# Dividing the attention shares before they are turned, and summing two heads and the skip projection in the transposed layout

**Profiler page.** The page is one execution under the profiler, slowest core; times in us unless marked ns, Lnnn a source line. Parts: engine busy times, 40 slices in busy tenths (PEclk is TensorE's granted clock), DMA queues, the critical chain, the costliest instruction groups (busy, mean ns, idle before and its releaser), DMA issues.

```text
span 702.6 us, 10909 instructions
## 1 busy us (share of the span) xinstructions
PE 610.7 (87%) x3673; PEld 514.3 (73%) x3673; DVE 399.8 (57%) x997; ACT 254.1 (36%) x452; POOL 137.7 (20%) x210
## 2 busy tenths in 40 slices
PE   3979747799979997999897999990998888999996
PEld 3938736469966996699656999990466666799995
DVE  5968697874447444766564221217448249557763
ACT  0031100576637663666211233220101600365572
POOL 2040361130000000011103555531101003112100
PEclk9989967999999998999996999996899999799999
DMA  7400000112000600010611999936000001012201
GB/s 204 150 15 0 0 1 0 45 48 73 1 1 5 189 0 0 1 61 1 223 39 46 280 355 360 339 120 178 1 0 1 0 1 45 1 48 88 90 0 36
DMA packets 42055, 53.52 MB, mean 76 GB/s; under 512 B 6693, under 2 KB 32754, under 8 KB 41897
## 3 DMA queue, kind: packets, MB, share of 16 engines
q1 hardware_dynamic: 39362, 46.45, 20.9%
q0 software_dynamic: 2400, 6.56, 2.9%
q10 hardware_dynamic: 260, 0.09, 0.1%
HBM read 48.53 MB, written 4.56 MB: 76 GB/s over the span
## 4 chain that ended last, share of the span: by engine, by line
PE 56%; issue 19%; DVE 16%; ACT 4%; DMA 2%; POOL 2%; POOLq 0%; DVEq 0%; SPq 0%; ACTq 0%
PE ps L1723 8%; PE ps L1327 7%; PE ps L1580 7%; PE ps L1589 6%; PE ps L1736 4%; PE ps L1320 4%; PE ps L1631 3%; PE ps L1471 3%; PE ps L1313 2%; PE ps L1516 2%; PE ps L1460 2%; POOL gneg L447 1%; DVE oh_src L757 1%; PE ps L1431 1%; PE ps L1302 1%
## 5 line engine op out<-in xcount | busy, mean ns | idle before, releaser
L1327 PE MATMUL ps<-oh_src,oh_dst 125*125 125x314 bf16 x425 | 64.8, 317 | 25.5 <-DVE oh_dst L759 25.5
L1327 PEld LDWEIGHTS ps<-oh_src,oh_dst 125*125 125x125 bf16 x425 | 60.8, 147 | 29.4 <-DVE oh_dst L759 14.7
L926 DVE CUSTOM_DVE_ANT_0 big<-ps,logc 125x628 f32<-125x628 f32 x60 | 48.7, 811 | 54.1 <-PE ps L1450 51.7
L1471 PE MATMUL ps<-vs,big 125*125 125x64 f32 x600 | 72.1, 267 | 0.0
L1471 PEld LDWEIGHTS ps<-vs,big 125*125 125x125 f32 x600 | 71.9, 188 | 0.0
L584 ACT ACTIVATE big<-big,gneg 125x628 f32<-125x628 f32 x60 | 49.2, 820 | 53.2 <-POOL gneg L447 53.2
L622 ACT ACTIVATE big<-ps,b_moe 128x128 f32<-128x128 f32 x100 | 28.6, 369 | 76.2 <-PE ps L1580 76.2
L1091 DVE COPY big<-ps 128x256 f32<-128x256 f32 x25 | 10.6, 424 | 71.6 <-PE ps L1589 44.1
L1460 PE MATMUL ps<-ident,big 125*125 125x125 f32 x300 | 45.8, 283 | 4.8 <-ACT big L591 4.5
L1516 PE MATMUL ps<-w_g,ident 128*128 128x512 f32 x50 | 30.9, 757 | 19.6 <-DVE ve_lny L708 15.9
L447 POOL TENSOR_TENSOR gneg<-gmax,minus_one 125x1 f32<-125x1 f32 x60 | 13.7, 229 | 154.7 <-DVE gmax L926 154.7
(11 more groups left out here) (351 smaller groups left out, 1217.2 us busy)
## 6 DMA issues: line engine op xcount, KB each, us to landing
ring<-in_moe_w SPq DMA_DIRECT2D x18, 512.0 KB, 5.6
spare<-in_moe_w SPq DMA_DIRECT2D x16, 512.0 KB, 6.1
ring<-in_ffn_w SPq DMA_DIRECT2D x24, 256.0 KB, 3.2
gw<-in_moe_w SPq DMA_DIRECT2D x8, 512.0 KB, 5.5
gw<-in_gw SPq DMA_DIRECT2D x3, 1024.0 KB
rows<-in_rows SPq DMA_DIRECT2D x1, 2375.0 KB
logc<-in_moe_w SPq DMA_DIRECT2D x4, 512.0 KB, 5.7
big<-in_moe_w SPq DMA_DIRECT2D x4, 512.0 KB, 6.1
```

Source lines behind the costliest of these rows:

```text
L926: dve.tensor_tensor_reduce(out=halves(probs[n % 3]), in0=pair(2 * (n % 2), TP), in1=halves(logc[:, n % NT, :]), scale=0.125, scalar=-3.0e3 ...
L1327: ins = mm(ps[0:TP, t, 0:HALF], oh_dst[:, u, t * TP:(t + 1) * TP], oh_src[:, u, 0:HALF], start=first, stop=last, skip_group_check=not (fir ...
L1471: last = mm(ps[0:TP, 6 + h % 2, t * 64:(t + 1) * 64], probs_T[n % 2][:, s, :], vs[:, s, h * 64:(h + 1) * 64], start=(s == 0), stop=(s == N ...
```

**Starting point.**

| what | value |
|---|---|
| time, median of 3 runs | 703.49 us |
| time of the profiled execution | 704.49 us |
| its span | 702.6 us |
| TensorE matmul busy | 610.7 us (87%) |
| VectorE busy | 399.8 us (57%) |
| ScalarE busy | 254.1 us (36%) |
| first attention layer, 153 to 195.5 us: TensorE busy, granted clock | 42.00 of 42.50 us, 1.00 |
| between first and second layer, 195.5 to 223 us | 23.07 of 27.50 us, 0.94 |
| second attention layer, 223 to 265 us | 41.50 of 42.00 us, 1.00 |
| between second and third layer, 265 to 295 us | 25.57 of 30.00 us, 0.89 |
| third attention layer, 295 to 341 us | 43.40 of 46.00 us, 1.00 |

**Reference program.**

```python
def _transformer_conv(x, src, dst, Wq, bq, Wk, bk, Wv, bv, Ws, bs):
    q = (x @ Wq + bq).reshape(N, H, Dh)
    k = (x @ Wk + bk).reshape(N, H, Dh)
    v = (x @ Wv + bv).reshape(N, H, Dh)
    qd = q[dst]
    ks_ = k[src]
    score = jnp.einsum('ehd,ehd->eh', qd, ks_) / np.sqrt(Dh)
    m = jax.ops.segment_max(score, dst, num_segments=N)
    ex = jnp.exp(score - m[dst])
    denom = jax.ops.segment_sum(ex, dst, num_segments=N)
    alpha = ex / denom[dst]
    msg = alpha[:, :, None] * v[src]
    out = jax.ops.segment_sum(msg, dst, num_segments=N)
    out = out.reshape(N, H * Dh)
    return out + x @ Ws + bs

def _batch_norm(x, gamma, beta):
    mean = jnp.mean(x, axis=0)
    var = jnp.var(x, axis=0)
    return gamma * (x - mean) * jax.lax.rsqrt(var + BN_EPS) + beta
```

**Patch.** Each softmax row is multiplied by the reciprocal of its sum on VectorE ahead of the turn (`share`), and the row maximum is kept negated, so that GpSimd's negation is gone. The turned shares of a whole head are kept in two areas (375 and 250 columns), and the weighing is done with the values as the stationary operand, padded with 64 columns of zeros so that two heads add into one 128-row PSUM area, in the layout that has features on partitions. The skip projection is computed in that layout too, into the same PSUM area ahead of the heads, so that the sums come out in the layout that the batch norm takes. Only the last layer is transposed back. The projections of a next layer begin with the first half of the features, which is normed during the steps. The three layers are written out instead of two in a loop. In the routing behind, the one-hot tables are made by four operations with broadcast operands in place of twenty. The diff is cut to its core; long removed passages are left out, since the functions stand above.

```diff
-ROWS_BANK = [2, 3, 4, 5, 7]
 MASK = -8.0e30
-HAS_EDGE = -1.0e29
+NO_EDGE = 1.0e29
+DEN_MIN = 1.0e-30
+V_PLACE = [(2, 0), (2, D), (3, 0), (3, D), (4, 0)]
+COLS_A = 3 * TP
+REGIONS = [(0, 375), (375, 625)]
...
+        v_pads = vs[:].rearrange("p t n -> p (t n)")[:, 0:NT * 384].rearrange("p (t m n) -> p t m n", t=NT, m=NC2)
+        v_only = v_pads.rearrange("p t m (a n) -> p t m a n", a=3)[:, :, :, 0:3:2, :]
...
+        probs_TA = big2[0:TP, 0:NT * COLS_A].rearrange("p (s n) -> p s n", s=NT)
+        probs_TB = big2[0:TP, NT * COLS_A:NT * N].rearrange("p (s n) -> p s n", s=NT)
...
+            for i in range(GL):
+                for m in range(NC2):
+                    if i < GL - 1:
+                        pool.wait_ge(S("g_var"), i * NC2 + m + 1)
                         pool.tensor_tensor(brs[:, m:m + 1], bve[:, m:m + 1], neg_half[:, 0:1], ALU.pow)\
                             .then_inc(S("g_rstd"), 1)
...
+                if i == GL - 1:
+                    rstd("ln2")
...
+            def sums_out(i, m, r):
+                a, b = REGIONS[r]
+                act.wait_ge(S("g_weighed"), i * WEIGHED + 4 * m + 3 + r)
+                act.activation(conv_T[:, m, a:b], ps[:, 6 + r, 0:b - a], ACT.Identity, bias=skip_cols[:, i, m:m + 1])                    .then_inc(S("g_out"), 1)
+            def normed(i, m):
+                act.wait_ge(S("g_affine"), i * NC2 + m + 1)
+                act.activation(n_T[:, m, 0:N], conv_T[:, m, 0:N], ACT.Relu, bias=bsc[:, 2, m:m + 1],
+                               scale=bsc[:, 0, m:m + 1]).then_inc(S("g_next"), 1)
+            def attention(i):
+                def probs_out(n):
+                    h, t = divmod(n, NT)
+                    act.wait_ge(S("g_turned"), i * STEPS + n + 1)
+                    if h and t == 0:
+                        act.wait_ge(S("g_weighed"), i * WEIGHED + 2 * h - 1)
+                    if h and t == 3:
+                        act.wait_ge(S("g_weighed"), i * WEIGHED + 2 * h)
+                    dst = probs_TA[:, :, t * TP:(t + 1) * TP] if t < 3 else probs_TB[:, :, (t - 3) * TP:(t - 2) * TP]
+                    act.activation(dst, quads(4), ACT.Copy).then_inc(S("g_probs_T"), 1)
+                for n in range(STEPS):
+                    act.wait_ge(S("g_max"), i * STEPS + n + 1)
+                    act.activation(probs[n % 3], probs[n % 3], ACT.Exp, bias=gneg[:, n:n + 1], scale=-1.0,
+                                   accum_out=gden[:, n:n + 1]).then_inc(S("g_exp"), 1)
+                    if n == 11:
+                        sums_out(i, 0, 0)
+                    if n in (5, 6):
+                        k_twice(i, n - 3)
+                    if n == 18 and i < GL - 1:
+                        normed(i, 0)
                     if n:
...
+                        probs_out(n - 1)
+                    if n == 13:
+                        sums_out(i, 0, 1)
+                probs_out(STEPS - 1)
+                for r in range(2):
+                    sums_out(i, 1, r)
+                if i < GL - 1:
+                    normed(i, 1)
+            act.wait_ge(S("gcols_loaded"), 16 + 16 * GL)
+            for i in range(GL):
+                project(i)
+                attention(i)
...
+            def share(i, n):
+                dve.wait_ge(S("g_exp"), i * STEPS + n + 1)
+                z = slice(n, n + 1)
+                own.link(tsc(gden[:, z], gden[:, z], DEN_MIN, None, ALU.max))
+                own.link(dve.reciprocal(gden[:, z], gden[:, z]))
+                tsc(probs[n % 3], probs[n % 3], gden[:, z], None, ALU.mult).then_inc(S("g_shares"), 1)
...
                     if n >= 3:
                         dve.wait_ge(S("g_turned"), i * STEPS + n - 2)
-                    dve.nop(nofuse=True)
-
                     dve.tensor_tensor_reduce(out=halves(probs[n % 3]), in0=pair(2 * (n % 2), TP),
-                                             in1=halves(logc[:, n % NT, :]), scale=0.125, scalar=-3.0e38,
-                                             op0=ALU.add, op1=ALU.max, accum_out=gmax[:, n:n + 1])\
+                                             in1=halves(logc[:, n % NT, :]), scale=-0.125, scalar=NO_EDGE,
+                                             op0=ALU.add, op1=ALU.min, accum_out=gneg[:, n:n + 1])\
                         .then_inc(S("g_max"), 1)
...
+                    if n == 0:
+                        k_low(i, 2)
+                        k_low(i, 3)
+                        for t in range(2, NT):
+                            v_in(i, t)
+                    if n:
+                        share(i, n - 1)
+                    if not last_layer:
+                        if n == 15:
+                            for r in range(2):
+                                stats_of(0, r)
+                            moments(0)
+                        if n == 17:
+                            affine(0)
+                    elif n in fillers:
                         fillers[n]()
...
+                share(i, STEPS - 1)
+                if not last_layer:
+                    for r in range(2):
+                        stats_of(1, r)
+                    moments(1)
+                    affine(1)
                     return
...
+                back(slice(0, 4), 0, ps[0:TP, 0, 0:512].rearrange("p (t n) -> p t n", t=4), 4)
+                back(slice(4, 5), 0, ps[0:TP, 1, 0:128].unsqueeze(1), 5)
+                back(slice(0, 3), 1, ps[0:TP, 3, 0:384].rearrange("p (t n) -> p t n", t=3), 8)
...
+            own.link(tt(tile_hot, tile_ids[:].unsqueeze(1).broadcast_to([TP, 2 * NT, MT]),
+                        slot[:, 1, :].unsqueeze(2).broadcast_to([TP, 2 * NT, MT]), ALU.is_equal))
+            tt(tile_hot, tile_hot, choice_ids[:].unsqueeze(2).broadcast_to([TP, 2 * NT, MT]), ALU.mult)\
+                .then_inc(S("tile_hot_ready"), 1)
+            for k in range(2):
+                z = slice(k * NT, (k + 1) * NT)
+                tt(row_hot[:, z, :], row_ids[:].unsqueeze(1).broadcast_to([TP, NT, SLOT]),
+                   slot[:, 2, z].unsqueeze(2).broadcast_to([TP, NT, SLOT]), ALU.is_equal).then_inc(S("hot_ready"), 1)
+            dve.wait_ge(S("hot_ready"), 2)
...
+            def proj_T(m0, bank, w, k):
+                for h in range(2):
+                    last = mm(ps[:, bank + h, 0:HALF], gw[:, w, k, m0:m0 + 128], n_T[:, k, h * HALF:(h + 1) * HALF],
+                              start=(k == 0), stop=(k == 1))
+                return last
+            def project(i):
                 pe.wait_ge(S("gw_loaded"), i * 32 + 32)
+                if i:
+                    pe.wait_ge(S("g_next"), i * NC2 - 1)
+                    pe.wait_ge(S("g_max"), i * STEPS)
+                proj_T(0, 0, 0, 0)
+                if i:
+                    proj_T(0, 4, 1, 0)
+                proj_T(128, 2, 0, 0)
+                if i:
+                    pe.wait_ge(S("g_next"), i * NC2)
+                for m in range(NC2):
+                    proj_T(m * 128, 2 * m, 0, 1).then_inc(S("g_q_done"), 1)
+                if not i:
+                    pe.wait_ge(S("my_out"), NT)
+                    proj_T(0, 4, 1, 0)
+                proj_T(0, 4, 1, 1).then_inc(S("g_k_done"), 1)
+                proj_T(128, 6, 1, 0)
+                proj_T(128, 6, 1, 1).then_inc(S("g_k_done"), 1)
+            def values(i, t):
+                bank, at = V_PLACE[t]
+                to_R(ps[0:TP, bank, at:at + D], lambda k: n_T[:, k, :], t, lambda k: gw[:, 2, k, :])\
+                    .then_inc(S("g_v_done"), 1)
+            def skip(i, m, r):
+                a, b = REGIONS[r]
+                if m:
+                    pe.wait_ge(S("g_out"), i * 4 + r + 1)
                 for k in range(NC2):
+                    last = mm(ps[:, 6 + r, 0:b - a], gw[:, 3, k, m * 128:(m + 1) * 128], n_T[:, k, a:b],
+                              start=(k == 0), stop=False)
+                last.then_inc(S("g_skip_done"), 1)
...
-                    pe.wait_ge(S("g_exp"), i * STEPS + n + 1)
+                    pe.wait_ge(S("g_shares"), i * STEPS + n + 1)
...
+                def weigh(h, a, b, sources):
+                    m, e = divmod(h, 2)
+                    bank, at, cols_T = (6, 0, probs_TA) if a < COLS_A else (7, COLS_A, probs_TB)
+                    if 0 in sources:
+                        pe.wait_ge(S("g_probs_T"), i * STEPS + h * NT + b // TP)
+                    for s in sources:
+                        end = e == 1 and s == NT - 1 and b in (COLS_A, N)
+                        last = mm(ps[:, bank, a - at:b - at], v_pads[:, s, m, e * 64:e * 64 + 128],
+                                  cols_T[:, s, a - at:b - at], start=False, stop=end, skip_group_check=not end)
+                    if sources[-1] == NT - 1 and b in (COLS_A, N):
+                        last.then_inc(S("g_weighed"), 1)
+                def turn_back(m, tiles):
+                    for t in tiles:
+                        if m == 0:
+                            dst = ps[0:TP, t // 4, t % 4 * 128:(t % 4 + 1) * 128]
```

(167 more changed lines are left out.)

169 lines of the change are left out of this document (38 added, 131 removed).

**Outcome.** Faster: a run takes 0.87% less time than it did.

The kernel after takes 698.38 us (median of 9 runs, 696.61 to 700.05), against 704.62 us for the kernel before on the same chip: ratio 0.9913, with a 95% interval from 0.9884 to 0.9943. That is 6.2 us or 0.9% faster. (The 703.49 us further up are the median of the first three of these 9 runs of the kernel before.) The profiled executions took 704.49 and 700.05 us, with spans of 702.6 and 698.3 us.

The account below looks back on a forecast made before the run. TensorE was taken to bound the attention. 9 us off between the layers and a one-hot stage cut from 4.3 to about 2.8 us, less some 2 us in the third layer, gave -8.5 us: 695 us, range 684 to 707 us.

Parts of the forecast that it names:

- the outcome given the most chance: Whole kernel: faster by over 1%, chance 0.55, against 0.30 for within 1% and 0.15 for slower.
- The mechanism named for the gain: Between the layers: the heads' turns and sum wait go; early projection on the normed half covers most of the remaining wait.
- the time between the layers: Two boundaries between attention layers: 4.5 us off each, 9 us in all.
- the one within the steps: Attention steps: no gain expected; VectorE's division, about 0.85 us, stays with the reduction below 2.23 us, so TensorE goes on bounding.
- the third layer's fillers: Third attention layer: VectorE's fillers delay the division; with the turn back they give some 2 us back.
- The weighing: Attention steps on TensorE: the new weighing costs 1.1 us a step, as much as the 1.20 us before.
- The one-hot stage: Routing behind the attention: the stage of 4.3 us should shrink to about 2.8 us.
- The third layer's end: Last attention layer: some 2 us given back for its turn back and for VectorE's fillers.
- The strongest other side: Attention steps: VectorE's step with the division comes to 2.5 us; 60 steps lose 16 us, kernel 711 us.

**Why the prediction was right in the time, and which term was wrong.**

The forecast was 695 us, 8.5 us faster, in a range of 684 to 707 us. Measured were 698.4 us against 704.6 us, 6.2 us faster, so time and direction came out as forecast; the outcome given the most chance, faster by over 1%, was just missed at 0.9%. The mechanism named for the gain was right. That the time came out so close is in part luck: a cost of 5.2 us was missing from the sum, and so was a gain from the clock of at least 1.4 us. Without the 1.83 us that a slower clock cost ahead of the attention, the stretches of the profiled pair add up to -6.1 us, as the medians say.

**The main cause is the time between the layers.** It was forecast at 9 us for two boundaries. From the last turn of a layer to the next projection the stretch fell from 8.11 and 8.65 us to 4.03 and 4.04 us, and the projection behind it gained another 0.42 and 1.02 us over the 3.08 us that moving the skip projection and the values of one tile behind the first scores takes off the first layer too. Together that is 10.1 us; 8.7 us of it, the part ahead of the projection, is what the forecast had counted. The run that shows it as a cause held the next layer's projections back until both halves of the features were normed and changed nothing else: it took 708.5 us, 10.1 us more than the kernel after, and more than the kernel before. Without the early start the change loses, and the new layout by itself gains nothing between the layers (41.3 us from last turn to first scores at both boundaries together, against 46.8 us before, of which 6.2 us only moved). Summing in the transposed layout makes that start possible, since the first two heads' features are complete and normed while the last two heads still run.

**A part of it is the clock, which the forecast had left out.** Before, TensorE came out of its waits at a granted clock of 0.90 and 0.87 over the projections; after, it stands at 1.00. With only the waits of the kernel before filled by matmuls that nobody reads, its two layers became 0.41 and 1.58 us shorter, 2.0 us together. The whole kernel became 4.7 us faster by that (701.0 against 705.7 us), the rest of it without a traced cause; so a part of what the change won can be had without the change. The run with the projections held back shows the reverse: 32 matmuls took 11.43 and 10.39 us at 0.76 and 0.84, in place of 8.90 us. Of its 10.8 us between the layers 4.0 us are this and 6.4 us the bare waits.

**The term that failed is the one within the steps.** The prediction said that VectorE's division, some 0.85 us a step, stays below the 2.23 us step and so costs nothing. Its size was right (0.93 us from the first of its operations to the end of the last), and so was the sum with the reduction, 1.67 us. But from projection to last turn, with the moved skip projection balanced, the three layers became 1.64, 1.63 and 1.92 us longer (for the first, -3.08 + 2.02 + 2.70; the others take the same -3.08 for the moved work). That is 5.2 us, of which the forecast had only the share of the third layer's fillers, about 0.3 us. With the division left out altogether the steps became 1.96, 1.94 and 5.04 us shorter, 8.9 us in all, about the 8.3 us that TensorE had waited for it. The 5.2 us is less than that in part because the 4.5 us that TensorE waited for ScalarE's copy before are gone. Work whose average is below the step's length is not hidden whole when the steps are uneven (1.9 to over 3 us) and when VectorE has other work in front: in the third layer, behind the norms of another branch, the turn waited 0.89 and 1.32 us for it. Some of the 5.2 us is the filling of the pipeline, where the second scores wait 0.9 us in each layer for VectorE to read the values; the prediction had no term for it.

**The weighing was right.** It was forecast to cost as much as before; TensorE is busy with it for 72.3 us after and 72.1 us before.

**The one-hot stage was right.** 1.5 us was forecast; the stretch fell from 6.82 to 4.99 us, by 1.83 us. With this stage alone put back the stretch took 6.62 us, and the kernel 700.0 us, 1.6 us more by the medians, with ranges that overlap.

**The third layer's end was about right.** 2 us was forecast for the turn back and VectorE's fillers; from the last turn to the turn behind the norm it takes 1.59 us more. The fillers added little that was new: they had made the third layer's steps 2.6 us longer than the first's in the kernel before, and 2.9 us after.

**The strongest other side did not come.** A division that paces every step would have meant 711 us; with the division left out, the first two layers' steps became only 0.1 us shorter each.

**Writing the layers out** is worth nothing that could be measured: done alone on the kernel before, it gave a ratio of 0.9984 with an interval from 0.9963 to 1.0006.

**What to carry to other kernels.**

Between two dependent stages, look for work of the next stage that needs only a part of the last one's result, and order the last stage so that this part is done early: here 12 matmuls over a norm decided whether the whole change won or lost. An engine's work hides under another's only step by step, so check a new link in the chain against the shortest step and against the steps in which its engine is held by other work. A share of "issue" in the chain of a looped stage is not a saving until the same stage, written out, is seen to run faster.

**What the runs showed of the hardware.**

Waits of 2.48 and 1.47 us, with 0.75 to 1.30 us of transposes between them, were followed by slow matmuls: the granted clock was 0.50 over the first 2.8 and 3.75 us of the two projections, 0.90 and 0.87 over the whole stretches to the first scores. Single TensorE instructions of 314 columns then came 0.52 us apart in place of 0.26 us, which are the two levels of 1.2 and 2.4 GHz. The Trainium skill, in "TensorE: Matmul & The Clock Gate", Part 1, says that the lower clock is the default and that activity releases it; this case's traces agree, with 1.00 after the waits were removed.

Not every such wait lowers the clock, and the same one does not always do so. Behind a wait of 2.83 or 2.84 us ahead of the attention, the same eight matmuls took 1.99 us in three of the seven profiled kernels and 3.52 to 3.68 us in the other four, though the instructions of this stretch are the same in all.

A slow clock can also hide another wait: with the waits of the kernel before filled by idle matmuls, the first half of the second boundary's projection went from half speed to full, and a wait of 0.69 us for the second half came to light.
